# Products with the values over 128 rows instead of 65 in three attention stages

**Profile.** How to read it: one execution, slowest core, us unless ns; L and a number is a source line. 1 busy time by engine, 2 the same in 40 slices (tenths; PEclk the granted TensorE clock), 3 DMA queues, 4 the chain that set the end, 5 groups by cost and what they waited for, 6 DMA issues and landing times. The chain is left out here.

```text
span 5188.1 us, 86777 instructions
## 1 busy us (share of the span) xinstructions
PE 4036.1 (78%) x34338; PEld 3182.7 (61%) x34338; DVE 3360.4 (65%) x3435; ACT 1437.2 (28%) x2628; POOL 1246.1 (24%) x670
## 2 busy tenths in 40 slices
PE   0379888998888978865766676668978888887888
PEld 0267666776666768754444454445767777775666
DVE  8764546545455654466999999995666556664444
ACT  1432223212221113212444444441022222222000
POOL 2321323213230000001555565550012111220000
PEclk9788777887778988777999999989976677667999
DMA  0410000000020000000000000001010000002000
GB/s 24 156 57 26 26 18 10 26 26 26 18 99 17 0 0 0 9 0 37 34 34 33 34 33 34 33 7 64 0 49 2 2 1 2 2 2 78 18 18 26
DMA packets 18205, 140.07 MB, mean 27 GB/s; under 512 B 3772, under 2 KB 4424, under 8 KB 6504
## 3 DMA queue, kind: packets, MB, share of 16 engines
q1 hardware_dynamic: 17896, 135.48, 6.7%
HBM read 109.65 MB, written 24.76 MB: 26 GB/s over the span
## 5 line engine op out<-in xcount | busy, mean ns | idle before, releaser
L325 PE MATMUL banks<-arena 128*128 128x260 bf16 x4864 | 1358.4, 279 | 185.7 <-DVE arena L379 99.5
L326 PE MATMUL banks<-arena 128*128 128x260 bf16 x4864 | 1348.9, 277 | 0.0
L327 PE MATMUL banks<-arena 128*128 128x260 bf16 x4864 | 1348.3, 277 | 0.0
L1559 POOL TENSOR_TENSOR arena<-arena 128x1040 f32<-128x1040 f32 x256 | 629.3, 2458 | 1317.5 <-POOLq L1487 889.6
L1657 PE MATMUL banks<-arena 128*128 128x260 f32 x2048 | 569.2, 427 | 221.4 <-DVE arena L1592 220.6
L325 PEld LDWEIGHTS banks<-arena 128*128 128x128 bf16 x4864 | 476.0, 98 | 292.1 <-issue 156.6
L1657 PEld LDWEIGHTS banks<-arena 128*128 128x128 f32 x2048 | 406.6, 207 | 381.3 <-DVE arena L1592 316.5
L1580 DVE TENSOR_TENSOR_SCAN arena<-banks,arena 128x1040 f32<-128x1040 f32 x256 | 591.7, 2311 | 8.3 <-issue 5.0
L326 PEld LDWEIGHTS banks<-arena 128*128 128x128 bf16 x4864 | 482.8, 99 | 123.8 <-issue 14.5
L1620 ACT ACTIVATE banks<-arena 128x256 f32<-128x256 f32 x1024 | 425.8, 463 | 375.3 <-DVE arena L1580 375.3
L327 PEld LDWEIGHTS banks<-arena 128*128 128x128 bf16 x4864 | 474.9, 98 | 83.1
(11 more groups left out here) (232 smaller groups left out, 5294.7 us busy)
## 6 DMA issues: line engine op xcount, KB each, us to landing
arena<-bc_scratch SPq DMA_DIRECT2D x8, 4160.0 KB, 13.7
arena<-h_scratch SPq DMA_DIRECT2D x16, 1040.0 KB, 4.9
arena<-in_qkv_w SPq DMA_DIRECT2D x12, 1024.0 KB, 4.9
h_scratch<-arena SPq DMA_DIRECT2D x1, 8320.0 KB, 22.4
out_h<-arena SPq DMA_DIRECT2D x8, 1040.0 KB, 3.9
arena<-in_base_w SPq DMA_DIRECT2D x8, 1024.0 KB, 8.0
h_scratch<-arena SPq DMA_DIRECT2D x7, 1040.0 KB, 4.6
arena<-h_scratch SPq DMA_DIRECT2D x1, 7280.0 KB, 21.3
```

Source lines behind the costliest of these rows:

```text
L325: pe.matmul(out, w_of(k, 0), x_of(k, 0), start=first and k == 0, stop=False)
L326: pe.matmul(out, w_of(k, 0), x_of(k, 1), start=False, stop=False)
L327: mm = pe.matmul(out, w_of(k, 1), x_of(k, 0), start=False, stop=last and k == kts - 1)
L1559: g.tensor_tensor(st[i % ST], ux[:, m, :].unsqueeze(1).broadcast_to([P, UN, CT]), words(BC_AT + slot * BC_W + q * UW, UN, CT), ALU.mult).t ...
```

**Timings so far.**

- time, median of 3 runs: 5201.69 us (5197.22 to 5202.77)
- profiled execution, its own time: 5190.13 us
- span of the profile: 5188.1 us
- mean granted TensorE clock: 0.833
- TensorE matmuls busy: 4036.1 us (78%)
- VectorE busy: 3360.4 us (65%)
- ScalarE, GpSimd busy: 1437.2 us (28%), 1246.1 us (24%)
- products with the values, first and last stage (L739): 4096 records, 359.5 us, idle before 47.0 us
- products with the values, third stage (L1377): 512 records, 77.7 us

**Task.**

```python
# layer 0: 32 heads of 32, causal
probs = jax.nn.softmax(scores, axis=-1)
ctx = jnp.einsum('bhqk,bkhd->bqhd', probs, v).reshape(b, s, e)
...
# layer 1: 4 heads of 256, sigmoid in place of softmax
attn = jnp.where(causal, jax.nn.sigmoid(scores * 4.0), 0.0)
out = jnp.einsum('bhts,bshd->bthd', attn, V)
...
# layer 3: 32 heads of 32, 8 of keys and values
probs = jax.nn.softmax(scores.astype(jnp.float32), axis=-1)
out = jnp.einsum('bhqk,bkhd->bqhd', probs, v).reshape(B, S, E)
```

**Modification.** The operands of these products, probabilities and values, are addressed on all 128 partitions instead of 65. Partitions 64 to 127 of these buffers are set to zero by VectorE ahead of each of the three stages; partition 64, the last token's, is written again in each round, the others stay zero. In the first and the last stage this is a block of its own, in the third it stands ahead of other work of VectorE in a block that was there. What is written in each round, and the outputs, are as before.

```diff
--- before.py
+++ after.py
@@ -618,6 +618,15 @@
         mx = [words(rt_at + 4 * CT + 16 * i, GH, rows=S) for i in range(SB)]
         rsum = [words(rt_at + 4 * CT + 16 * (SB + i), GH, rows=S) for i in range(SB)]
         assert GH * S <= 4 * CT and rt_at + 4 * CT + 32 * SB <= WORDS
+        pt_all = [words(pt_at + i * QT * S, QT * S) for i in range(2)]
+
+        def clear_rest(v, *bufs):
+
+            for x in bufs:
+                x = x[64:P] if len(x.shape) == 2 else x[64:P].rearrange("p a b -> p (a b)") if len(x.shape) == 3 \
+                    else x[64:P].rearrange("p a b c -> p (a b c)")
+                v.memset(x, 0.0).then_inc(V.done(f"clear{V.here}"), 1)
+
         s_ps = PS[0:S, 1:5, 0:QT * S].rearrange("p j (m k) -> p j m k", m=QT)
         def heads16(x):
@@ -736,7 +745,7 @@
                 if u == 0 and free_at is not None:
                     pe.wait_ge(free_sem, free_at)
                 for j in range(4):
-                    mm = pe.matmul(out_of(u, j), v_of(u, j), pt_buf[u % 2][:, j * S:(j + 1) * S],
+                    mm = pe.matmul(out_of(u, j), v_of(u, j), pt_all[u % 2][:, j * S:(j + 1) * S],
                                    start=True, stop=True)
                 mm.then_inc(PE.done(f"O{g}_{u}" if u < 3 else f"O{g}"), 1)
@@ -773,8 +782,16 @@
         WA.layer([f"hi{u}" for u, _ in units], 1)
         WV.layer([f"lo{u}" for u, _ in units], 1)
         v_tok = [words(vb_at + i * D, D, rows=S) for i in range(2)]
+        v_all = [words(vb_at + i * D, D) for i in range(2)]
         NQ = 3 * KT
+        V.layer([f"clear{i}" for i in range(4)], 1)
+        with nc.Block() as block:
+            @block.vector
+            def _(v):
+                clear_rest(v, pt_all[0], pt_all[1], v_all[0], v_all[1])
+
+        V.close()
         V.layer([f"{x}{m}" for m in range(2 * KT) for x in ("rs", "rr", "rh", "rl")]
                 + [x for g in range(GROUPS + LAG + 1) for x in
                    ([f"rest{g - LAG - 1}"] if g > LAG else []) + ([f"mask{g}", f"max{g}"] if g < GROUPS else [])
@@ -975,7 +992,7 @@
                             scores_p(pe, c, g, False)
                         if g >= LAG:
                             values_p(pe, c, g - LAG,
-                                     lambda u, j, q=g - LAG: v_tok[q // 2 % 2][:, (q % 2 * 16 + 4 * u + j) * HD:
+                                     lambda u, j, q=g - LAG: v_all[q // 2 % 2][:, (q % 2 * 16 + 4 * u + j) * HD:
                                                                            (q % 2 * 16 + 4 * u + j) * HD + HD],
                                      lambda u, j: PS[32 * j:32 * j + 32, 7, u * S:(u + 1) * S],
                                      V.sem, V.at(f"rest{g - LAG - 1}", c) if g > LAG else None,
@@ -1265,10 +1282,12 @@
         v3_tok = [words(o + CW + i * D, D, rows=S) for i in range(CB)]
         att = words(o + CW + CB * D, CB, HDH, S, rows=S)
         qk = words(o + CW + CB * D + CB * HDH * S, KT)
+        v3_all = [words(o + CW + i * D, D) for i in range(CB)]
+        att_all = words(o + CW + CB * D, CB, HDH, S)
         xnb = [xn, xc]
         VT_BANK, O_BANK = (5, 1, 5, 1), (5, 6, 7, 3, 4)
         KX = Steps(sem("bound_key_steps"))
-        V.layer(["qk"], 1)
+        V.layer([f"clear{i}" for i in range(5)] + ["qk"], 1)
         KX.layer(["kx"], NC + 1)
         ln_open(LN_BY_TENSOR)
@@ -1279,6 +1298,7 @@
         with nc.Block() as block:
             @block.vector
             def _(v):
+                clear_rest(v, *v3_all, att_all)
                 v.tensor_tensor(qk, bind["q"], bind["k"], ALU.mult).then_inc(V.done("qk"), 1)
                 v.wait_ge(V.sem, V.at("qk"))
                 bound_keys_v(v, 0, xn)
@@ -1374,8 +1394,8 @@
                             elif m == 2:
                                 pe.wait_ge(V.sem, V.prev("res7", c))
                             for b in range(CB):
-                                mm = pe.matmul(PS[:, O_BANK[m % 5], b * S:(b + 1) * S], v3_tok[b][:, m * P:m * P + P],
-                                               att[:, b, m // 2, :], start=True, stop=True)
+                                mm = pe.matmul(PS[:, O_BANK[m % 5], b * S:(b + 1) * S], v3_all[b][:, m * P:m * P + P],
+                                               att_all[:, b, m // 2, :], start=True, stop=True)
                             mm.then_inc(PE.done(f"O{m}"), 1)
         for t in (V, AC, PE, KX):
@@ -1827,6 +1847,14 @@
         WA.layer([f"hi{u}" for u, _ in units], 1)
         WV.layer([f"lo{u}" for u, _ in units], 1)
         v7 = words(vb_at, CB, 256, rows=S)
+        v7_all = words(vb_at, CB, 256)
+        V.layer([f"clear{i}" for i in range(3)], 1)
+        with nc.Block() as block:
+            @block.vector
+            def _(v):
+                clear_rest(v, pt_all[0], pt_all[1], v7_all)
+
+        V.close()
         NQ7, NR7 = 12, 10
         V.layer([f"{x}{m}" for m in range(NR7) for x in ("rs", "rr", "rh", "rl")]
                 + [x for g in range(GROUPS + LAG + 1) for x in
@@ -1950,7 +1978,7 @@
                             scores_p(pe, c, g, True)
                         if g >= LAG:
                             values_p(pe, c, g - LAG,
-                                     lambda u, j, q=g - LAG: v7[:, q // 2, (q % 2 * 4 + j) * HD:(q % 2 * 4 + j) * HD + HD],
+                                     lambda u, j, q=g - LAG: v7_all[:, q // 2, (q % 2 * 4 + j) * HD:(q % 2 * 4 + j) * HD + HD],
                                      lambda u, j: PS[32 * u:32 * u + 32, 7, j * S:(j + 1) * S],
                                      V.sem, V.at(f"ctx{g - LAG - 1}", c) if g > LAG else V.prev("ctx7", c),
                                      lambda u, q=g: [(AC.sem, AC.at(f"pt{q - LAG - 1}_{2 + u}", c))] if q > LAG else
```

**Forecast.** TensorE, issuing the products one after the other at its granted clock, was taken to set the pace. 5201.7 + 10 (clearing) - 26 (third stage) - some 8 (other two stages) gave 5178 us, range 5080 to 5214.

**Effect.** Faster: a run takes 1.0% less time than it did.

The changed kernel takes 5146.15 us (median of four runs, 5139.02 to 5152.19) against 5201.22 us: ratio 0.9898, 95% interval 0.9886 to 0.991, that is 55 us less. The forecast was 24 us less. The profiled executions are 5148.83 us after and 5190.13 us before, so the traces show 41 of the 55 us.

The account below looks back on a forecast made before the run.

Parts of the forecast that it names:

- +10 for clearing: Ahead of the three stages, other engines waiting: clears at most 11.0 us; with two more block boundaries, +10 us.
- -26 for the third stage: Third stage: if fuller rows hold the clock, products and sums behind them save about 1.7 + 1.6 us in 8 chunks.
- -8 for the first and last attention stage: Little expected, some 8 us, as 65-row transposes and 32-row scores stay; tail of some 100 us if the clock rises.
- The cause: TensorE's products with the values: the number of rows in use may set the granted clock; busy time alone does not.
- The fuller rows cost nothing in themselves: Products with the values: a 128-row contraction streams the same 65 columns, so at equal clock nothing gets shorter.
- The way to the other side: Rows do not enter into the clock; only clearing and block boundaries remain, 5213 us; slower was given 0.23.

**Why the prediction was right in its cause and wrong in its size.**

The forecast was 24 us less, made of +10 for clearing, -26 for the third stage and -8 for the first and last attention stage. Measured were 55 us less. Of the 31 us between them 17.5 lie in the term for clearing, 8 in the one for the first and last attention stage and 5 in the third stage's.

**The cause was right: TensorE's clock, through the rows.** The prediction read from the third stage that products over 65 rows let the clock fall although TensorE was busy throughout, and that fuller rows might hold it. Shown: with the clears kept and only the third stage's products taken from 65 to 128 rows, the kernel went from 5189.86 to 5158.52 us, and that stage from 242 us at a mean granted clock of 0.84 to 210 us at 0.98. It has the same number of products, on the same data plus zeros. That 31 us is the largest part of the 55 us measured.

The Trainium skill ("TensorE: Matmul & The Clock Gate", section "What's actually happening") says that the gate follows how busy TensorE has been recently. By that alone the 65-row products, with TensorE busy in every microsecond of them, would have kept 2.4 GHz; this case's trace has the granted clock fall from 1.00 to 0.50 in their midst. How the clock depends on the rows is open: 96 rows in place of 128 left the third stage at 241.6 us.

**The fuller rows cost nothing in themselves, as forecast.** At the high clock 64 records of the third stage's products take 7.25 us over 128 rows, 0.113 us each; over 65 rows the first 46, nearly all at that clock, took 5.38 us, 0.117 us each. The Trainium skill, on the same page (section "Why this matters for your kernels"), puts a product over 32 rows at the time of one over 128; this case compares 65 rows with 128, and its rows agree.

**The step that failed by most: "the clearing, with two more block boundaries, +10 us".** As instructions it was nearly right: the clears take about 2.7, 5.2 and 1.6 us ahead of the three stages, some 9.5 us with the gaps between them. But clears and blocks alone, with every product at 65 rows, made the kernel 7.5 us *faster* in the median (5189.86 against 5197.33 us, interval 1 to 11 us). The term put at nothing what the added instructions do to the stages that they do not belong to. What the traces show is a gain in a stage that the change doesn't touch. In the kernel before, TensorE stood still for 6 to 7 us at three turns of the last feed-forward stage's loop, with 32 packets of instructions moved in that stage; with the added instructions it moved 5, the waits were gone, and the stage took 414.3 us in place of 428.1. The waits came back in a second profile of the kernel before, and none of the five kernels with the clears has them. So the added instructions take the waits away; that they do it by moving the loop's code is argued, not shown, as no run moved the code without the clears. Nor do the traces add up to the 7.5 us: the traced execution with the clears alone was 5 us longer than that of the kernel before, 14 us less in that stage and 19 us more elsewhere, 10.7 of them in the stretches with clears. How the rest of the sum comes about is open.

The Trainium skill ("Runtime: NRT & Kernel Launch", section "Instruction fetch mechanics") says that instructions come in blocks of 16 KiB, that TensorE holds 128 KiB of them, and that a jump to a block not held waits for its transfer. The 0.52 MB in 32 packets agree with the block size. An estimate by that page of the Trainium skill: some 415 weight loads and as many products a chunk (3320 records of each in the stage's eight chunks), two chunks a turn, are 1660 instructions or between six and seven blocks of 256, so that with its other instructions the loop may just fit in one place and just not in another. No run here shows the capacity.

**The step that failed next: "I expect little" in the first and last attention stage, 8 us.** The last one alone brought 16 us in the median: 5189.86 to 5173.74 us with only its products at 128 rows. The argument was that unchanged transposes of 65 rows and scores of 32 rows between the products would keep the clock down. In the first attention stage the clock did stay at 0.50 through all groups, but in the last its mean rose from 0.67 to 0.76. A difference that the prediction had not weighed: in the last stage the four products of a step write to one strip of 32 output rows and take 1.07 us at the low clock, in the first they write to four strips and take 0.44 us. That this decides is argued, not shown. The gain is also uneven: the stage, from its first to its last added context, took 808, 799 and 789 us in three kernels whose code for it is the same, against 817 us before, and the six executions with this stage alone changed range from 5165.90 to 5183.49 us. And it is capped: 55 us less work of TensorE became 16 to 19 us, since TensorE then waits for VectorE, 50.8 us before these products in place of 10.5.

**Third stage: 26 us forecast, 31 us measured.** The mechanism held, the size of a chunk was off. The forecast took as the pattern one chunk whose products take 9.15 us. That was the quickest of the trace: the others ran to 10.28 us, because the clock falls at another point in each. The high-clock value, 7.5 us forecast, measured 7.25 us. The slow sums behind the products were counted for eight chunks, and seven have them.

**The sum.** -7.5 (clears and blocks) -31.3 (third stage) -16.1 (last attention stage) = -54.9 us; measured -55.1 us. That this closes to 0.2 us is luck: the medians of the kernel before are 4 us apart (5197.33 and 5201.22 us), and from the clears alone to the changed kernel it is 43.7 us where the two parts give 47.5. The first attention stage gained nothing from its rows: it took 1178.0 us in the changed kernel and 1178.1 us with the clears alone, against 1174.9 us before. The way to the other side, that rows do not enter into the clock and 5213 us result, is refuted by the third stage alone, and even the clears by themselves would not have led there.

**What to carry to other kernels.**

Where the granted clock falls to one half in a stretch that TensorE fills without a gap, look at how many rows its products use: filling the contraction to all 128 rows with zeros cleared once cost nothing a product here and gave back the clock of what came behind it as well. Expect the whole gain only where TensorE sets the pace; in the last attention stage most of it became a wait for VectorE. And before a difference is put down to an edit, compare the stages that the edit does not touch: a few added instructions took waits of 6 to 7 us from three turns of a loop that runs after them.

**What the runs showed that was not expected.**

- 96 rows in place of 65 gave nothing (third stage 241.6 us, the clock again at 0.50 within the products), while 128 rows gave 30 us.
- A raised clock in the last attention stage shortened the unchanged 65-row transposes from 327 to 286 ns in the mean.
- A loop's turn cost TensorE 6 to 7 us, three times in one stage, and after the addition of some instructions ahead of it none.
- With the same code for it the last attention stage took 789 to 808 us from one execution to the next.
